# A graph and mixture-of-experts layer: made rows from a bf16 table in three pieces, 17 of 64 columns made

**Profiler page.** How to read it: one execution, slowest core, us unless ns; L and a number is a source line. 1 busy time by engine, 2 the same in 40 slices (tenths; PEclk the granted TensorE clock), 3 DMA queues, 4 the chain that set the end, 5 groups by cost and what they waited for, 6 DMA issues and landing times.

```text
span 2757.5 us, 35848 instructions
## 1 busy us (share of the span) xinstructions
PE 2169.0 (79%) x10545; PEld 1649.3 (60%) x10545; DVE 2151.3 (78%) x4492; ACT 933.3 (34%) x2608; POOL 1777.1 (64%) x1751
## 2 busy tenths in 40 slices
PE   0674777777777666666666999999999999999458
PEld 0332455545544544544455988888888888888356
DVE  8588787777877777777778368888888888888684
ACT  4641233333333333333335422222222222222155
POOL 0000677777777776766673777777777777777560
PEclk9986787899897899999996799999999999999669
DMA  5331233333333333333335111222222222111434
GB/s 176 117 112 57 82 106 104 105 105 107 102 105 105 107 108 104 106 104 106 104 100 187 21 41 46 47 54 47 46 47 67 46 47 46 24 24 24 129 118 167
DMA packets 148063, 237.70 MB, mean 86 GB/s; under 512 B 43240, under 2 KB 107740, under 8 KB 147616
## 3 DMA queue, kind: packets, MB, share of 16 engines
q0 software_dynamic: 68192, 119.51, 18.3%
q1 hardware_dynamic: 79680, 115.90, 12.2%
HBM read 174.80 MB, written 60.45 MB: 85 GB/s over the span
## 4 chain that ended last, share of the span: by engine, by line
POOL 37%; PE 19%; DVE 17%; issue 16%; DMA 7%; ACT 3%; ACTq 1%; DVEq 0%; POOLq 0%
POOL work L558 35%; PE ps L1541 6%; DMA work<-messages,work 6%; PE ps L1480 6%; DVE work L731 4%; DVE acc L616 3%; DVE acc L617 2%; POOL first_target_terms L575 2%; PE ps L1758 2%; ACT acc L1322 1%; PE ps L1493 1%; PE ps L1608 1%; ACT acc L1252 1%; PE ps L1741 1%; DVE x_sb L782 1%
## 5 line engine op out<-in xcount | busy, mean ns | idle before, releaser
L558 POOL DMA_INDIRECT work<-messages,work x832 | 883.0, 1061 | 570.4 <-DVE signal_word L717 277.6
L558 POOL DMA_INDIRECT work<-gat_rows,work x784 | 784.9, 1001 | 238.9 <-issue 238.9
L1541 PE MATMUL ps<-work 128*128 128x256 f32 x1664 | 555.8, 438 | 157.2 <-DMA work<-messages,work 113.9
L1322 ACT ACTIVATE acc<-work 128x256 f32 x832 | 346.6, 417 | 792.8 <-DVE work L731 732.7
L731 DVE SCALAR_TENSOR_TENSOR work<-work,ps 128x256 f32<-128x256 f32 x831 | 396.1, 477 | 252.3 <-PE ps L1541 226.3
L1541 PEld LDWEIGHTS ps<-work 128*128 128x128 f32 x1664 | 308.5, 210 | 317.3 <-DMA work<-messages,work 210.6
L1386 ACT ACTIVATE work<-ps,b_col 128x128 f32<-128x128 f32 x784 | 224.1, 369 | 738.9 <-PE ps L1480 738.5
L1480 PEld LDWEIGHTS ps<-acc,work 128*128 128x128 f32 x3136 | 382.6, 193 | 51.2
L1480 PE MATMUL ps<-acc,work 128*128 128x128 f32 x3136 | 383.4, 276 | 0.0
L1686 PE MATMUL ps<-work 128*128 128x256 f32 x1568 | 371.0, 379 | 0.7 <-ACT work L1386 0.7
L1711 PE MATMUL ps<-hrow,work 128*128 128x400 f32 x960 | 357.4, 500 | 0.5 <-DVE work L1032 0.5
(11 more groups left out here) (293 smaller groups left out, 2395.0 us busy)
## 6 DMA issues: line engine op xcount, KB each, us to landing
experts_out<-work SPq DMA_DIRECT2D x37, 512.0 KB, 2.7
work<-experts_out SPq DMA_DIRECT2D x37, 512.0 KB, 6.2
work<-messages,work POOLq DMA_INDIRECT x832, 2.8
work<-x_n_t SPq DMA_DIRECT2D x98, 128.0 KB
work<-gat_rows,work POOLq DMA_INDIRECT x784
running_sums<-work SPq DMA_DIRECT2D x16, 768.0 KB, 4.6
x_n_t<-acc SPq DMA_DIRECT2D x49, 128.0 KB, 1.8
messages<-acc SPq DMA_DIRECT2D x49, 128.0 KB, 1.7
```

The source lines that it names most:

```text
L558: gp.indirect_dma_start(out=dest, out_offset=None, in_=table, in_offset=bass.IndirectOffsetOnAxis(ap=column, axis=0)).then_inc(arrived, 16)
L1322: A(acc[:, bass.ds(at, D)], run[n % R_RING], ACT.Copy).then_inc(conv_kept, 1)
L1541: M(ps[:, 5 + n % BANKS, 0:D], oh[n // G % 2][:, n % G * P:(n % G + 1) * P], rows[n % ROWS_RING], start=True, stop=True).then_inc(conv_psu ...
```

**Timings so far.**

| | us |
|---|---|
| time, median of 3 | 2758.33 (2757.13 to 2760.40) |
| the profiled execution | 2759.71, span 2757.5 |
| TensorE busy | 2169.0 (79%) |
| VectorE busy | 2151.3 (78%) |
| GpSimd busy | 1777.1 (64%) |
| ScalarE busy | 933.3 (34%) |

**Computes.**

```python
h = (x_flat @ W_gat).reshape(M, HEADS, NUM_EXPERTS)      # 16 values a node
a_src = (h * att_src).sum(-1)
a_dst = (h * att_dst).sum(-1)
e = leaky_relu(a_src[src] + a_dst[dst], 0.2)
e_max = segment_max(e, dst)
ee = exp(e - e_max[dst])
denom = segment_sum(ee, dst)
alpha = ee / (denom[dst] + 1e-16)
agg = segment_sum(h[src] * alpha[:, :, None], dst)
...
for ei in range(NUM_EXPERTS):
    hh = gelu(x @ W1[ei] + b1[ei])
    out = out + g[..., None] * (hh @ W2[ei] + b2[ei])
```

**Modification.** The number of made columns of a chunk goes from 15 to 17, so 47 are fetched. The table of h is held as three bf16 tensors whose sum is the fp32 value, built once by VectorE before the chunks, and the one-hots become bf16; each half of a made column is three bf16 matmuls that accumulate in one bank in place of one fp32 matmul. The flags of the segments (`keep`) become f16. The exponentials of a chunk are written over their arguments, which removes a buffer. Two small tensors move elsewhere in memory.

```diff
-MADE = 15
+MADE = 17
+PIECES = 3
 FETCHED = CW - MADE
...
-        keep = lasting.take(W)
+        keep = lasting.take(W, F16)
...
-        z_both, e_both = in_k.take(2 * GH * CW), in_k.take(2 * GH * CW)
-        gg, ee, ff, fwd = (a[:, k * GH * CW:(k + 1) * GH * CW] for a in (z_both, e_both) for k in range(2))
+        z_both = in_k.take(2 * GH * CW)
+        gg, ee = (z_both[:, k * GH * CW:(k + 1) * GH * CW] for k in range(2))
...
-        made_oh = [in_d.take(2 * P) for _ in range(2)]
+        made_oh = [in_d.take(2 * P, BF16) for _ in range(2)]
...
+        table = [in_k.take(HW * NB, BF16)] + [in_d.take(HW * NB, BF16) for _ in range(PIECES - 1)]
...
+            dve.wait_ge(hrow_ready, NB // XG)
+            rest = picked.rearrange("p (t r) -> p t r", r=HW)
+            table3 = [a.rearrange("p (t r) -> p t r", r=HW) for a in table]
+            h3 = hrow.rearrange("p (t r) -> p t r", r=ROW)[:, :, 0:HW]
+            do(V.tensor_copy(table3[0], h3))
+            do(V.tensor_tensor(rest, h3, table3[0], ALU.subtract))
+            do(V.tensor_copy(table3[1], rest))
+            V.tensor_tensor(table3[2], rest, table3[1], ALU.subtract).then_inc(table_ready, 1)
+            dve.wait_ge(table_ready, 1)
...
-                A(e_both, z_both, ACT.Exp).then_inc(chunk_e, 1)
+                A(z_both, z_both, ACT.Exp).then_inc(chunk_e, 1)
...
                 pe.wait_ge(made_oh_ready, n // 2 + 1)
+                if n == 0:
+                    pe.wait_ge(table_ready, 1)
                 for h, (a, b) in enumerate(HALVES):
                     if 2 * n + h >= 3:
                         pe.wait_ge(made_taken, 2 * n + h - 2)
-                    M(ps[:, 4 + (2 * n + h) % 3, 0:(b - a) * HW], made_oh[n // 2 % 2][:, n % 2 * P:(n % 2 + 1) * P],
-                      hrow3[:, a:b, 0:HW], start=True, stop=True).then_inc(made_psum, 1)
+                    for k in range(PIECES):
+                        ins = M(ps[:, 4 + (2 * n + h) % 3, 0:(b - a) * HW],
+                                made_oh[n // 2 % 2][:, n % 2 * P:(n % 2 + 1) * P], table[k][:, a * HW:b * HW],
+                                start=(k == 0), stop=(k == PIECES - 1))
+                    ins.then_inc(made_psum, 1)
```

More of the change, by code:

```diff
@@ L299, in layer @@
         st1, st2 = in_f.take(NB), in_f.take(NB)
-        before = in_f.take(NE * NE)
         oh1 = [in_f.take(P) for _ in range(4)]
-        past_first = in_f.take(NB)
         assert in_f.at <= lasting.at
@@ L309, in layer @@
         oh1u = [in_g.take(P) for _ in range(4)]
+        before, past_first = in_g.take(NE * NE), in_g.take(NB)
         ps = ctx.enter_context(nc.psum_tensor("ps", [P, 8, BANK], F32))
@@ L355, in layer @@
         chunk_z, chunk_e, chunk_done = sem("chunk_z"), sem("chunk_e"), sem("chunk_done")
+        table_ready = sem("table_ready")
         end_in = [sem(f"end_in{k}") for k in range(len(PARTS))]
@@ L951, in keep_expert @@
                                 ).then_inc(y_kept, 1)
-            ad4, z4, fw4, g4, e4, f4 = (a.rearrange("p (h j) -> p h j", h=GH) for a in (adf, zz, fwd, gg, ee, ff))
+            ad4, z4, g4, e4 = (a.rearrange("p (h j) -> p h j", h=GH) for a in (adf, zz, gg, ee))
             def per_head(ap):
@@ L999, in sum_chunk @@
                 do(V.tensor_tensor(m4, m4,
-                                   fw4.rearrange("p h (a j) -> p h a j", a=1).broadcast_to((P, GH, GC, CW)), ALU.mult))
+                                   e4.rearrange("p h (a j) -> p h a j", a=1).broadcast_to((P, GH, GC, CW)), ALU.mult))
                 for f in range(SUMS):
@@ L1003, in sum_chunk @@
                         yield
-                    h, x = (f // GC, r[:, f]) if f < HW else (f - HW, fw4[:, f - HW])
-                    st.did(V.tensor_tensor_scan(o[:, f], f4[:, h], x, o_old[:, f, CW - 1:CW] if c else 0.0,
+                    h, x = (f // GC, r[:, f]) if f < HW else (f - HW, e4[:, f - HW])
+                    st.did(V.tensor_tensor_scan(o[:, f], g4[:, h], x, o_old[:, f, CW - 1:CW] if c else 0.0,
                                                 ALU.mult, ALU.add))
@@ L1700, in spread_lo @@
                 ins.then_inc(lo_spread, 1)
-            hrow3 = hrow.rearrange("p (t r) -> p t r", r=ROW)
             def make_rows(n):
```

**Outcome.** New time over old: 0.9914, so faster.

The changed kernel takes 2732.87 us (2728.88 to 2737.15), the kernel before 2757.73 us beside it (2755.69 to 2760.40): a ratio of 0.9914, 95% interval 0.990 to 0.9929. That is 24.9 us less, inside the range forecast of 2713 to 2745 us, and 12 us above the 2721 us predicted. The profiled execution took 2728.88 us, span 2727.1 us.

A forecast was written before the change was run, and what follows sets the result against it. The prediction took GpSimd's gathers to set the end, with TensorE's loop close behind. Dropping 32 gathers saves 42 us, nearly all arriving, less a few for handshakes: 2721 us, range 2713 to 2745.

The forecast's parts named there:

- The gathers set the end before, at 1.31 us each; 32 fewer are 42 us.: Stage from about 1560 to 2590 us: GpSimd's gathers never wait for another engine; dropping 32 takes 42 us off.
- VectorE's 67 us for 32 more made columns, and 4 us for the table, fit into its waits for TensorE.: Same stage: VectorE's added work fits its 97 us of waits for expert outputs and 17 us at the end, if waits shrink.
- TensorE comes out some 10 us shorter.: TensorE's loop of experts and made columns: cheaper passes return 67 us over 240 columns, 32 new columns take 57 us.
- The gathers stay the longest of the three, and the handshakes of VectorE and TensorE take back a few.: End of the stage: gathers still finish last, nearly all their 42 us arrives, less a few for the nearly full engines' handshakes.
- The in-place exponents and the f16 flags move nothing.: Exponentials written over their arguments and the f16 segment flags were claimed to have no effect on the time.
- The rival, that VectorE's 71 us come on top at 2812 us,: VectorE's waits for TensorE stay; its 71 us, less 17 us slack, are added, ending at 2812 us; chance of slower 0.08.

**Why the prediction was right in its direction and short in its size.**

The main cause of the measured 24.9 us is that GpSimd issues 752 gathers in place of 784 in a stretch whose end the gathers set, and that the bf16 table makes room on TensorE for the columns made instead. Both halves are shown: the new table with 15 made columns took 2757.3 us, as long as the kernel before (ratio 0.999), and 17 made columns with the fp32 table took 2797.1 us, 1.4% longer. Of the 42 us that the dropped gathers freed not all arrived, since the loop in which TensorE and VectorE run the experts and the made columns now ends last.

- **The gathers set the end before, at 1.31 us each; 32 fewer are 42 us.** Right. VectorE sat 16.5 us at the end until the last gather had landed, and a gather with its issue cost the same after. With TensorE made lighter (two of the three bf16 passes of a made column) the kernel came to 2717.7 us, and with VectorE made lighter (the sum that ends a made row over 25 of 49 blocks) to 2719.9 us, against 2760.2 us for the kernel before beside them: 42.5 and 40.3 us, all of it.
- **VectorE's 67 us for 32 more made columns, and 4 us for the table, fit into its waits for TensorE.** Right in kind: its waits for expert outputs fell from 97 to 67 us and its wait for the last gathers went, and its busy time in a steady stretch of 900 us rose from 767 to 818 us. Building the table took 3.6 us.
- **TensorE comes out some 10 us shorter.** This estimate of its work was too small. A made column takes it 0.99 us from start to start in place of 1.32 us; 16 chunks of 17 columns in place of 15 are 272 x 0.99 - 240 x 1.32 = -47 us. The sum priced a column by the durations of its records, 2.05 us in fp32 and an estimated 1.77 us in bf16. Records of neighbouring matmuls overlap, so both prices were too high, and the 32 new columns were put at 57 us where 32 are enough. With VectorE's sum cut, TensorE was full and the loop took 988.5 us against 1031.6 before, 43 us less.
- **The gathers stay the longest of the three, and the handshakes of VectorE and TensorE take back a few.** This step failed. The loop shrank by only 10.5 us, from 1031.6 to 1021.1 us, so about 33 us of TensorE's 43 went into waits: its matmuls now wait 33.5 us for VectorE to empty a bank of made rows (0.5 us before), and VectorE still waits for expert outputs. The loop ended at 2563.8 us, 13 us after the last gather was issued, and the step that needs the fetched rows came at 2566.2 us; with either engine made lighter, that step came at 2553.8 us. So some 12 us of the 42 stayed behind in the profiled execution, the fastest of its four, and 17 us between the medians.
- **The comparison that was left out.** The prediction's own figures showed it: the loop had ended 16.5 us before the gathers landed and was to become 10 us shorter, so only 26.5 of the gathers' 42 us could arrive before it ends last. The stretch became 26.8 us shorter. That the loop shrank by just about the forecast 10 us is luck, since TensorE's 43 us and the waits' 33 us were both missed and nearly cancel.
- **The in-place exponents and the f16 flags move nothing.** With 15 made columns they were all in the kernel and it took the time of the kernel before; but there the gathers set the end, so a small gain or cost could not show. The steps themselves hardly moved: the exponential of a chunk took 630 ns before and 629 ns after, and a scan over the flags 332 and 334 ns; the short step of VectorE that reads them once a chunk fell from 262 to 195 ns, 1 us in all. Singly they were not tried.
- **The rival, that VectorE's 71 us come on top at 2812 us,** would have needed its waits for TensorE to stay as they were; the cheaper column shortened them. With the fp32 table the time did go that way, to 2797 us, but through TensorE, which was the full engine there, 898 of 900 us.

What stays open is which order of the work, or how many banks, would bring back the 33 us of waits between the two engines; nothing here tried it. Of these some 12 us would reach the end, as the two lighter runs show, and then the gathers set it again.

**What to carry to other kernels.**

When three engines run a stretch side by side, write down the new end of each one after the change, not only the saving on the one that ends last: here GpSimd's gathers got 42 us shorter and the loop of TensorE and VectorE let 25 of them through. Two engines that pass banks to each other can take longer than either would alone: here they were busy 97% and 91% of the time, and the loop took 1021 us where TensorE's own work was 988 us and VectorE's at most 995 us. An optimisation that is worth nothing by itself can still pay for another one: the bf16 table alone brought nothing clear of the noise (ratio 0.999, 0.9975 to 1.0006), and without it the two extra columns cost 1.4%.

**What was not expected of the hardware.**

Three bf16 passes in place of one fp32 matmul were a full quarter cheaper, 0.99 us a made column against 1.32 us at the same granted clock of 1.00 (the 2.4 GHz level), although three records of 0.33 us stand against two of 0.51 us. The durations of these records hardly tell the price: 400 columns read 333 ns, 384 read 327 ns, and six such passes follow each other in 0.99 us, 165 ns each. Each pass has a weight load of 98 ns; in the trace the six loads of a column lie beside its matmuls, from 1555.90 to 1556.88 us for a column whose matmuls start at 1556.12 us and the next at 1557.11 us.
